# Graph layer on 8 cores: the second half of z moved behind tile 25's sum, other column splits for the last four tiles, and the output closed by VectorE in pairs of blocks

## The chip, the cores and the metric

One Trainium2 chip, all 8 of its cores, one launch. The cores don't talk to each other: each computes 512 of the 4096 output rows from its own inputs. The time of a run is the device time in microseconds of the slowest core.

## The reference

```
h    = relu(layernorm(x))                 # x: 4096 x 256, eps 1e-5, no affine
A    = adj + I                            # adj: 4096 x 4096 of zeros and ones, about 0.2% ones,
deg  = A.sum(axis=1)                      #      more of them among the low node numbers
dinv = where(deg > 0, rsqrt(deg), 0)
A    = dinv[:, None] * A * dinv[None, :]
H    = concat(h[:2048] @ weightr, h[2048:] @ weightd)
out  = x + leaky_relu(A @ H + bias, 0.01)
```

All in fp32.

## The kernel before

**Tiling.** A core owns 512 nodes (4 own tiles of 128) and has 28 tiles of other nodes. For each other tile it needs the degree of every node that touches an own node, which is the sum of that node's whole row of adj (4096 numbers). SyncE loads the own columns of adj, transposed (`adjT`, 8 transfers of 1 MB). VectorE finds in them which nodes are needed at all and writes an index list (`fetch`); GpSimd fetches the rows of those nodes with indirect DMAs into a ring of six slots of 128 x 4352 (`slots`). These fetches are most of the traffic.

**A tile of 0 to 23** arrives with its x row beside its adj row. ScalarE and VectorE share the sum of the row: ScalarE sums the first `ACT_COLS` = 2176 columns (line 274, with an accumulator), VectorE the rest, adding the left half of them to the right half in one instruction, so that 1920 columns are 960 elements (line 377). From mean, variance and degree come a scale per node (degree on VectorE, root on ScalarE, scale on VectorE), ScalarE scales the rectified row (line 295), and TensorE adds the tile to z, x-transposed times columns (line 618): tiles 0 to 13 to the first half of z, tiles 14 to 23 to the second.

**z to y.** `take_z(half)` is two VectorE multiplications of 128x512 out of PSUM by `dinv_row` (line 536); TensorE then multiplies z by the weights into the four y blocks (`weigh_first` after tile 15, `weigh_second` at the end). `weigh_second` waits for each of the two column blocks of the second z (`z_ready`).

**The last four tiles, 24 to 27** (`DIRECT`), are weighed ahead of time and wait in `direct` for one factor alone, that of their degree; TensorE then adds them straight into y (`add_direct`, line 684). Only their adj rows are fetched (`direct_rows`), the last tile's in three parts by columns (`LAST_PARTS`, `last0` to `last2`: 2048, 1280 and 768 columns), each with its own semaphore. ScalarE sums 1536 columns of tiles 24 to 26 and 768, 512 and 256 of the three parts; VectorE sums the rest. For each of them VectorE adds the two partial sums (line 450; line 482 for later parts), inverts (lines 455, 457), ScalarE takes the root (line 287), and VectorE makes and applies the factor (lines 465, 467, 470).

**Order.** Each engine runs a list written out by hand. At the end VectorE's is: sum, add, invert and scale of tile 24; `take_z(1)`; sum, add, invert and scale of 25; sum, add, invert of 26; sum of last part 0; scale of 26; the other parts; invert and scale of 27. ScalarE's is: sum of 24, root 24, sum 25, root 25, sum 26, sum of part 0, root 26, sums of parts 1 and 2, root 27. TensorE's is: `add_direct(0)`, `weigh_second`, `add_direct(1)` to `(3)`. The ring's fetches for these tiles are all issued before their sums begin, since a fetch waits only for the slot of the tile six before it.

**Close.** ScalarE copies each of the 4 y blocks out of PSUM as the last `add_direct` makes it (line 351), VectorE applies the leaky rectifier to each (line 599), and the residual `xs` is added by GpSimd for blocks 0 and 1 (line 262) and by VectorE for blocks 2 and 3 (line 603). SyncE sends blocks 0 and 1 as one transfer, then 2, then 3 (lines 214, 216, 218).

Of the kernel before, what the change touches and what calls it, by code (L numbers as in the profile page):

```python
# [11 lines left out]
ALU = mybir.AluOpType  # L12
# [8 lines left out]
OWN_TILES = OWN // P  # L21
# [17 lines left out]
LAGGING = 6  # L39
ACT_COLS = 2176  # L40
LAST_PARTS = [(0, 2048), (2048, 3328), (3328, 4096)]
DIRECT_ACT_COLS = 1536
LAST_ACT = [768, 512, 256]
DEG_ROW_AT = 2
OWN_DEGREES_AT = 4
OWN_ROOT_AT = 5
# [5 lines left out]
TAKE_FIRST_AT = 16  # L52
WEIGH_FIRST_AFTER = 15
SCALE_COLUMNS_AT = 17
POOL_BLOCKS = 2
EPS = 1e-5
SLOPE = 0.01
FLOOR = 2.0 ** -100
# [7 lines left out]
def build_program():  # L66
    nc = bacc.Bacc("TRN2", target_bir_lowering=False, num_devices=CORES)
# [12 lines left out]
    out = nc.dram_tensor("out", [P, OWN_TILES, C], F32, kind="ExternalOutput").ap()  # L80

    with ExitStack() as ctx:
# [6 lines left out]
        def sem(name):  # L89
            return ctx.enter_context(nc.semaphore(name))  # L90
# [3 lines left out]
        xs = sb("xs", [P, OWN_TILES, C])  # L94
# [56 lines left out]
        dve_step = sem("dve_step")  # L151
# [26 lines left out]
        direct_ready = sem("direct_ready")  # L178
        y_made = sem("y_made")
        y_copied = sem("y_copied")  # L180
        y_leaky = sem("y_leaky")
        y_ready_pool = sem("y_ready_pool")
        y_ready_dve = sem("y_ready_dve")
        out_done = sem("out_done")

        def x_rows(t):
# [5 lines left out]
        def arrived(t):  # L192
            return 16 * (t // RING + 1)
# [9 lines left out]
        @block.sync  # L203
        def _(sp):
            sp.dma_start(xs[:], x_own).then_inc(x_in, 16)
            sp.dma_start(direct[:], x_direct).then_inc(x_direct_in, 16)
            sp.dma_start(adjT[:, OTHERS:, :], own_columns).then_inc(own_columns_in, 16)
            for k in range(OTHER_CHUNKS):
                sp.dma_start(adjT[:, k * CHUNK:(k + 1) * CHUNK, :], other_columns[k]).then_inc(columns_in[k], 16)  # L209
            sp.dma_start(w_sb[:], weights).then_inc(consts_in, 16)  # L210
            sp.dma_start(bias_sb[:], bias).then_inc(consts_in, 16)

            sp.wait_ge(y_ready_pool, POOL_BLOCKS)
            sp.dma_start(out[:, 0:2, :], y_sb[:, 0:2, :]).then_inc(out_done, 16)
            sp.wait_ge(y_ready_dve, 1)
            sp.dma_start(out[:, 2:3, :], y_sb[:, 2:3, :]).then_inc(out_done, 16)
            sp.wait_ge(y_ready_dve, 2)
            sp.dma_start(out[:, 3:4, :], y_sb[:, 3:4, :]).then_inc(out_done, 16)
            sp.wait_ge(out_done, 16 * 3)

        @block.gpsimd
        def _(pool):
# [15 lines left out]
            for t in range(OTHERS):  # L238
# [15 lines left out]
                else:  # L254
                    for n, (a, b) in enumerate(LAST_PARTS):
                        nc.gpsimd.indirect_dma_start(  # L256
                            out=slots[:, t % RING, C + a:C + b], out_offset=None, in_=last_parts[n][:, :],
                            in_offset=at, bounds_check=P - 1, oob_is_err=False).then_inc(got_last[n], 16)

            for b in range(POOL_BLOCKS):  # L260
                pool.wait_ge(y_leaky, b + 1)
                nc.gpsimd.tensor_tensor(y_sb[:, b, :], y_sb[:, b, :], xs[:, b, :], ALU.add).then_inc(y_ready_pool, 1)  # L262

        @block.scalar
        def _(act):
# [88 lines left out]
        def _(dve):  # L354
            steps = [0]

            def mark(ins):
                ins.then_inc(dve_step, 1)
                steps[0] += 1
                return steps[0]  # L360
# [81 lines left out]
            def sum_direct(t):  # L442
                dve.wait_ge(got[t % RING], arrived(t))
                sum_columns(t, DIRECT_ACT_COLS, N, t)

            def add_direct_sums(t):
                one = slice(t, t + 1)
                dve.wait_ge(act_summed, t + 1)
                dve.wait_ge(dve_step, steps[0])
                step(nc.vector.scalar_tensor_tensor(out=degree[:, one], in0=sum_dve[:, one], scalar=1.0,  # L450
                                                    in1=sum_act[:, one], op0=ALU.add, op1=ALU.add))
# [75 lines left out]
            def take_z(half):  # L527
                dve.wait_ge(dinv_row_ready, 1)
                if half == 0:
                    dve.wait_ge(tile_added, HALF)  # L530
                else:
                    dve.wait_ge(first_weighed, 1)
                for k in range(KC):
                    if half == 1:
                        dve.wait_ge(second_made, k + 1)
                    nc.vector.tensor_tensor(z_sb[:, k], z_ps[:, half, k], dinv_row[:],  # L536
                                            ALU.mult).then_inc(z_ready[half], 1)
# [37 lines left out]

            for n in range(2):
                sum_direct(DIRECT[n])
                add_direct_sums(DIRECT[n])
                invert_direct(DIRECT[n])
                scale_direct(n)  # L580
                if n == 0:
                    take_z(1)
            sum_direct(DIRECT[2])
            add_direct_sums(DIRECT[2])
            invert_direct(DIRECT[2])
# [7 lines left out]
            invert_direct(LAST)  # L593
            scale_direct(3)

            for b in range(OWN_TILES):
                y = y_sb[:, b, :]
                dve.wait_ge(y_copied, b + 1)
                nc.vector.scalar_tensor_tensor(out=y, in0=y, scalar=SLOPE, in1=y, op0=ALU.mult,  # L599
                                               op1=ALU.max).then_inc(y_leaky, 1)  # L600
                if b >= POOL_BLOCKS:
                    dve.wait_ge(y_leaky, b + 1)
                    nc.vector.tensor_tensor(y, y, xs[:, b, :], ALU.add).then_inc(y_ready_dve, 1)  # L603

        @block.tensor
        def _(pe):
# [172 lines left out]
```

## Time and profile before

| | |
|---|---|
| time, median of 3 runs | 160.67 us (159.48 to 161.8) |
| the profiled execution, slowest core | 161.41 us |
| its span, first to last instruction, core 2 | 159.6 us |
| spans of the 8 cores | 154.4 to 159.6 us |
| busy on core 2: PE, PEld, DVE, ACT, POOL | 112.0, 48.9, 116.0, 86.0, 49.5 us |
| moved by DMA on core 2 | 45.74 MB, mean 287 GB/s |

The span counts from a core's first to its last instruction; the time of the execution is 1.8 us longer. Engines: PE is TensorE's matmul, PEld its weight load, DVE VectorE, ACT ScalarE, POOL GpSimd, SPq SyncE's queue. L274 is line 274 of the kernel before. In the timeline a row has its start, its length, engine, line, operation, output and input with their shapes, a count where several are merged, and in brackets how long the engine was idle before and what ended that.

### The profile page before, as it was taken

The page shows a single profiled execution, that of the slowest core. Times are in us where ns is not written, and L with a number is a line of the kernel's source. Part 1 is how long each engine was busy: PE and PEld are TensorE (multiplying, and loading weights), DVE is VectorE, ACT ScalarE, POOL GpSimd, SP SyncE. Part 2 cuts the span into 40 slices and gives each one's busy share as a digit, 9 for nine tenths or more (in the row PEclk, how much of TensorE's full clock was granted, in tenths as well). Part 3 has the DMA queues.
Part 4 walks back from the last instruction along what each step waited for, and adds up shares of the span by engine and source line. Part 5 has one row for each costly group of instructions (what it writes and reads, how often), then busy time and mean ns, then how long its engine had stood idle before and what let it go on. Part 6 is the DMA issues. An engine that isn't in the chain of part 4 may idle for free.

```text
span 159.6 us, 1269 instructions; the slowest of 8 cores (154.4 to 159.6 us)
## 1 busy us (share of the span) xinstructions
PE 112.0 (70%) x290; PEld 48.9 (31%) x290; DVE 116.0 (73%) x359; ACT 86.0 (54%) x120; POOL 49.5 (31%) x45
## 2 busy tenths in 40 slices
PE   0003999999924058478999459799999960999640
PEld 0000111112104022224456125254554420468430
DVE  0999977992977493999998147528989716778864
ACT  8993000001467392969995167841968716626340
POOL 8992000770222222206754222022153720000021
PEclk9999999999995558999999956999999996599999
DMA  5999999999999999996899999999999999952003
GB/s 182 225 298 312 327 335 329 325 353 319 321 336 327 327 336 336 306 314 210 277 303 312 314 336 340 340 332 340 345 322 348 328 347 324 298 213 92 5 0 131
DMA packets 6281, 45.74 MB, mean 287 GB/s; under 512 B 2252, under 2 KB 2509, under 8 KB 3207
## 3 DMA queue, kind: packets, MB, share of 16 engines
q0 software_dynamic: 4256, 35.18, 65.9%
q1 hardware_dynamic: 2018, 10.49, 20.9%
q14 instruction: 5, 0.04, 0.1%
q8 instruction: 2, 0.03, 0.1%
HBM read 71.83 MB, written 0.52 MB: 453 GB/s over the span
## 4 chain that ended last, share of the span: by engine, by line
DMA 59%; DVE 15%; ACT 11%; issue 7%; SPq 2%; POOL 2%; PE 2%; POOLq 0%; DVEq 0%
DMA slots<-table,fetch 32%; DMA adjT<-columns 14%; DMA slots<-last,fetch 13%; ACT slots L274 8%; DVE slots L377 2%; ACT g L295 2%; SPq L209 2%; POOL slots L256 1%; DVE own_rows L599 1%; DVE stats L391 1%; DVE g L383 1%; PE z_ps L618 1%; POOL slots L251 1%; DVE z_sb L536 1%; DVE own_rows L603 1%
## 5 line engine op out<-in xcount | busy, mean ns | idle before, releaser
L274 ACT ACTIVATE slots<-slots 128x2176 f32<-128x2176 f32 (+4 forms) x30 | 54.6, 1821 | 47.1 <-DMA slots<-table,fetch 45.4
L618 PE MATMUL z_ps<-adjT,g 128*128 128x512 f32 x96 | 49.5, 661 | 20.3 <-ACT g L295 20.3
L247 POOL DMA_INDIRECT slots<-table,fetch x24 | 27.5, 1146 | 71.3 <-ACT slots L274 36.9
L609 PE MATMUL deg_ps<-adjT,ones 128*1 128x512 f32 x64 | 30.4, 640 | 14.6 <-DMA adjT<-columns 14.6
L377 DVE SCALAR_TENSOR_TENSOR slots<-slots 128x960 f32<-128x960 f32 (+4 forms) x30 | 33.7, 1122 | 0.9 <-DMA slots<-direct_rows,fetch 0.8
L618 PEld LDWEIGHTS z_ps<-adjT,g 128*128 128x128 f32 x96 | 19.5, 212 | 44.5 <-ACT g L295 24.3
L391 DVE BATCH_NORM_STATS2 stats<-slots 128x6 f32<-128x256 f32 x24 | 10.2, 423 | 18.0 <-DMA slots<-table,fetch 17.8
L609 PEld LDWEIGHTS deg_ps<-adjT,ones 128*1 128x1 f32 x64 | 5.6, 88 | 38.6 <-issue 38.6
L368 DVE TENSOR_REDUCE most<-adjT 128x4 f32<-128x2048 f32 x7 | 16.0, 2281 | 1.8 <-DMA adjT<-columns 1.7
L295 ACT ACTIVATE g<-g,c 128x256 f32<-128x256 f32 x24 | 10.8, 498 | 5.1 <-DVE c L419 5.1
L269 ACT ACTIVATE slots<-ones 128x4352 f32<-128x4352 f32 x3 | 11.2, 3812 | 0.0
L235 POOL MEMSET slots<- 128x4352 f32 x3 | 11.0, 3714 | 0.0
L287 ACT ACTIVATE root<-inverse 128x2 f32<-128x2 f32 (+1 forms) x16 | 3.1, 196 | 14.2 <-DVE inverse L402 7.7
L262 POOL TENSOR_TENSOR own_rows<-own_rows,xs 128x256 f32<-128x256 f32 x2 | 1.8, 912 | 25.8 <-DVE own_rows L599 25.8
L383 DVE TENSOR_SCALAR g<-slots,meanvar 128x256 f32<-128x256 f32 x24 | 8.5, 353 | 0.9
L502 DVE TENSOR_SCALAR own_rows<-xs,meanvar 128x256 f32<-128x256 f32 x4 | 7.6, 1966 | 0.0
L640 PE MATMUL z_ps<-adjT,own_rows 128*128 128x512 f32 x16 | 7.5, 592 | 0.0
L536 DVE TENSOR_TENSOR z_sb<-z_ps,dinv_row 128x512 f32<-128x512 f32 x4 | 2.7, 689 | 6.0 <-PE z_ps L618 5.9
L500 DVE TENSOR_SCALAR own_in<-meanvar 128x4 f32<-128x4 f32 x1 | 6.8, 6790 | 0.0
L251 POOL DMA_INDIRECT slots<-direct_rows,fetch x3 | 4.2, 1394 | 7.8 <-ACT slots L274 7.2
L684 PE MATMUL y_ps<-direct,adjT 128*128 128x256 f32 x16 | 4.3, 388 | 2.7 <-DVE direct L470 2.7
L274 ACT ACTIVATION_READ_ACCUMULATOR slots<-slots 128x1 f32 x30 | 5.6, 187 | 0.0
(81 smaller groups left out, 111.8 us busy)
## 6 DMA issues: line engine op xcount, KB each, us to landing
adjT<-columns SPq DMA_DIRECT2D x7, 1024.0 KB, 18.4
adjT<-own_columns SPq DMA_DIRECT2D x1, 1024.0 KB, 9.1
xs<-x_own SPq DMA_DIRECT2D x1, 512.0 KB, 3.5
direct<-x_direct SPq DMA_DIRECT2D x1, 512.0 KB, 5.7
w_sb<-weights SPq DMA_DIRECT2D x1, 512.0 KB
slots<-table,fetch POOLq DMA_INDIRECT x24, 17.7
out<-own_rows SPq DMA_DIRECT2D x1, 256.0 KB, 2.1
out<-own_rows SPq DMA_DIRECT2D x2, 128.0 KB, 1.9
```

Source lines behind the costliest of these rows:

```text
L235: nc.gpsimd.memset(slots[:, s, :], 0.0).then_inc(slot_cleared[s], 1)
L247: nc.gpsimd.indirect_dma_start(out=slots[:, t % RING, :], out_offset=None, in_=table[:, :], in_offset=at, bounds_check=DIRECT[0] * P - 1, ...
L269: nc.scalar.activation(slots[:, s, :], ones[:, 0:1].broadcast_to([P, ROW]), ACT.Copy, scale=0.0).then_inc(slot_cleared[s], 1)
L274: nc.scalar.activation(cols, cols, ACT.Copy, accum_out=sum_act[:, at:at + 1]).then_inc(act_summed, 1)
L295: nc.scalar.activation(g[:, t % BUFS, :], g[:, t % BUFS, :], ACT.Copy, scale=c[:, t:t + 1]).then_inc(g_ready, 1)
L368: step(nc.vector.tensor_reduce(most[:, s], adjT[:, s, :], AX_X, ALU.max, apply_absolute_value=True))
L377: return mark(nc.vector.scalar_tensor_tensor(out=left, in0=left, scalar=0.0, in1=right, op0=ALU.add, op1=ALU.add, accum_out=sum_dve[:, at: ...
L383: return nc.vector.tensor_scalar(g[:, t % BUFS, :], x_rows(t), meanvar[:, t, 0:1], 0.0, ALU.subtract, ALU.max)
L391: read = mark(nc.vector.bn_stats(stats[:, t, :], x_rows(t)))
L502: ins = nc.vector.tensor_scalar(g_own[:, o, :], xs[:, o, :], meanvar[:, OTHERS + o, 0:1], 0.0, ALU.subtract, ALU.max)
L609: ins = pe.matmul(colsum_ps, ones[:, 0:1], adjT[:, t, :], start=(first and t == t0), stop=(last and t == t1 - 1))
L618: ins = pe.matmul(z_ps[:, half, k, :], g[:, t % BUFS, k * P:(k + 1) * P], adjT[:, t, :], start=first, stop=last)
```

## The change

Three edits. The second z is taken between the sum of tile 25 and the addition of its partial sums, not between the scale of tile 24 and the sum of tile 25. ScalarE sums 2176 columns of tiles 24 to 26 (before 1536) and 1024, 640 and 256 of the last tile's parts (before 768, 512 and 256); VectorE has the rest, so 960 elements (before 1280), and 512, 320 and 256 (before 640, 384 and 256). In the close GpSimd has no part: VectorE rectifies blocks 0 and 1, adds the residual to both in one instruction of 128x512, then does the same with 2 and 3, and SyncE sends two transfers of two blocks.

```diff
--- before.py
+++ after.py
@@ -39,8 +39,8 @@
 LAGGING = 6
 ACT_COLS = 2176
 LAST_PARTS = [(0, 2048), (2048, 3328), (3328, 4096)]
-DIRECT_ACT_COLS = 1536
-LAST_ACT = [768, 512, 256]
+DIRECT_ACT_COLS = 2176
+LAST_ACT = [1024, 640, 256]
 DEG_ROW_AT = 2
 OWN_DEGREES_AT = 4
 OWN_ROOT_AT = 5
@@ -52,7 +52,6 @@
 TAKE_FIRST_AT = 16
 WEIGH_FIRST_AFTER = 15
 SCALE_COLUMNS_AT = 17
-POOL_BLOCKS = 2
 EPS = 1e-5
 SLOPE = 0.01
 FLOOR = 2.0 ** -100
@@ -178,9 +177,7 @@
         direct_ready = sem("direct_ready")
         y_made = sem("y_made")
         y_copied = sem("y_copied")
-        y_leaky = sem("y_leaky")
-        y_ready_pool = sem("y_ready_pool")
-        y_ready_dve = sem("y_ready_dve")
+        y_ready = sem("y_ready")
         out_done = sem("out_done")
 
         def x_rows(t):
@@ -210,13 +207,10 @@
             sp.dma_start(w_sb[:], weights).then_inc(consts_in, 16)
             sp.dma_start(bias_sb[:], bias).then_inc(consts_in, 16)
 
-            sp.wait_ge(y_ready_pool, POOL_BLOCKS)
-            sp.dma_start(out[:, 0:2, :], y_sb[:, 0:2, :]).then_inc(out_done, 16)
-            sp.wait_ge(y_ready_dve, 1)
-            sp.dma_start(out[:, 2:3, :], y_sb[:, 2:3, :]).then_inc(out_done, 16)
-            sp.wait_ge(y_ready_dve, 2)
-            sp.dma_start(out[:, 3:4, :], y_sb[:, 3:4, :]).then_inc(out_done, 16)
-            sp.wait_ge(out_done, 16 * 3)
+            for h in range(2):
+                sp.wait_ge(y_ready, h + 1)
+                sp.dma_start(out[:, 2 * h:2 * h + 2, :], y_sb[:, 2 * h:2 * h + 2, :]).then_inc(out_done, 16)
+            sp.wait_ge(out_done, 16 * 2)
 
         @block.gpsimd
         def _(pool):
@@ -256,10 +250,6 @@
                         nc.gpsimd.indirect_dma_start(
                             out=slots[:, t % RING, C + a:C + b], out_offset=None, in_=last_parts[n][:, :],
                             in_offset=at, bounds_check=P - 1, oob_is_err=False).then_inc(got_last[n], 16)
-
-            for b in range(POOL_BLOCKS):
-                pool.wait_ge(y_leaky, b + 1)
-                nc.gpsimd.tensor_tensor(y_sb[:, b, :], y_sb[:, b, :], xs[:, b, :], ALU.add).then_inc(y_ready_pool, 1)
 
         @block.scalar
         def _(act):
@@ -575,11 +565,11 @@
 
             for n in range(2):
                 sum_direct(DIRECT[n])
+                if n == 1:
+                    take_z(1)
                 add_direct_sums(DIRECT[n])
                 invert_direct(DIRECT[n])
                 scale_direct(n)
-                if n == 0:
-                    take_z(1)
             sum_direct(DIRECT[2])
             add_direct_sums(DIRECT[2])
             invert_direct(DIRECT[2])
@@ -593,14 +583,14 @@
             invert_direct(LAST)
             scale_direct(3)
 
-            for b in range(OWN_TILES):
-                y = y_sb[:, b, :]
-                dve.wait_ge(y_copied, b + 1)
-                nc.vector.scalar_tensor_tensor(out=y, in0=y, scalar=SLOPE, in1=y, op0=ALU.mult,
-                                               op1=ALU.max).then_inc(y_leaky, 1)
-                if b >= POOL_BLOCKS:
-                    dve.wait_ge(y_leaky, b + 1)
-                    nc.vector.tensor_tensor(y, y, xs[:, b, :], ALU.add).then_inc(y_ready_dve, 1)
+            for h in range(2):
+                s = slice(2 * h, 2 * h + 2)
+                for b in (2 * h, 2 * h + 1):
+                    dve.wait_ge(y_copied, b + 1)
+                    leaky = mark(nc.vector.scalar_tensor_tensor(out=y_sb[:, b, :], in0=y_sb[:, b, :], scalar=SLOPE,
+                                                                in1=y_sb[:, b, :], op0=ALU.mult, op1=ALU.max))
+                dve.wait_ge(dve_step, leaky)
+                nc.vector.tensor_tensor(y_sb[:, s, :], y_sb[:, s, :], xs[:, s, :], ALU.add).then_inc(y_ready, 1)
 
         @block.tensor
         def _(pe):
```

## Rows read from the trace of the kernel before

**Rows 1.** Span and granted TensorE clock of each core.
```profile
core 0: 158.6 us, clock 0.898
core 1: 157.8 us, clock 0.913
core 2: 159.6 us, clock 0.914
core 3: 156.1 us, clock 0.903
```

**Rows 2.** Core 2, the chain that ended last: start us, us, what.
```profile
127.74 20.92 DMA slots<-last,fetch
```

**Rows 3.** Core 2, timeline of tiles 23 to 26: start us, us, engine, line, operation.
```profile
131.23 2.02 ACT L274 ACTIVATE slots<-slots 128x2176 f32<-128x2176 f32 x1 [3.29 <-DMA slots<-table,fetch]
131.58 1.14 DVE L377 SCALAR_TENSOR_TENSOR slots<-slots 128x960 f32<-128x960 f32 x1
...
137.39 0.16 DVE L450 SCALAR_TENSOR_TENSOR degree<-sum_dve,sum_act 128x1 f32<-128x1 f32 x1
...
139.06 1.48 ACT L274 ACTIVATE slots<-slots 128x1536 f32<-128x1536 f32 x1 [0.88 <-DMA slots<-direct_rows,fetch]
...
140.61 1.45 DVE L536 TENSOR_TENSOR z_sb<-z_ps,dinv_row 128x512 f32<-128x512 f32 x2 [1.37 <-PE z_ps L618]
...
142.90 1.03 PE L644 MATMUL y_ps<-w_sb,z_sb 128*128 128x256 f32 x4
...
143.57 0.16 DVE L450 SCALAR_TENSOR_TENSOR degree<-sum_dve,sum_act 128x1 f32<-128x1 f32 x1
...
145.34 1.49 DVE L377 SCALAR_TENSOR_TENSOR slots<-slots 128x1280 f32<-128x1280 f32 x1
```

**Rows 4.** Core 2, timeline of tile 27 in its three parts.
```profile
146.53 0.85 ACT L274 ACTIVATE slots<-slots 128x768 f32<-128x768 f32 x1 [0.62 <-DMA slots<-last,fetch]
...
146.94 0.16 DVE L450 SCALAR_TENSOR_TENSOR degree<-sum_dve,sum_act 128x1 f32<-128x1 f32 x1
...
147.52 0.81 DVE L377 SCALAR_TENSOR_TENSOR slots<-slots 128x640 f32<-128x640 f32 x1
...
147.89 0.63 ACT L274 ACTIVATE slots<-slots 128x512 f32<-128x512 f32 x1 [0.16 <-DMA slots<-last,fetch]
...
148.26 0.27 DVE L465 TENSOR_SCALAR square<-root,product 128x1 f32<-128x1 f32 x1
```

**Rows 5.** Core 2, timeline of the last add and the close.
```profile
152.94 1.10 PE L684 MATMUL y_ps<-direct,adjT 128*128 128x256 f32 x4 [1.53 <-DVE direct L470]
...
154.05 1.72 DVE L599 SCALAR_TENSOR_TENSOR own_rows<-own_rows 128x256 f32<-128x256 f32 x3 [1.26 <-ACT own_rows L351]
...
155.80 0.83 DVE L603 TENSOR_TENSOR own_rows<-own_rows,xs 128x256 f32<-128x256 f32 x1
...
156.55 0.41 DVE L599 SCALAR_TENSOR_TENSOR own_rows<-own_rows 128x256 f32<-128x256 f32 x1
...
157.45 0.33 SPq L218 DMA_DIRECT2D out<-own_rows  x1
```

**Rows 6.** The page, DMA issues: engine, count, KB each, us to landing.
```profile
out<-own_rows SPq DMA_DIRECT2D x1, 256.0 KB, 2.1
out<-own_rows SPq DMA_DIRECT2D x2, 128.0 KB, 1.9
```

**Rows 7.** Core 0, timeline: the second column block of the second z.
```profile
140.40 0.69 DVE L536 TENSOR_TENSOR z_sb<-z_ps,dinv_row 128x512 f32<-128x512 f32 x1 [0.50 <-PE z_ps L618]
```

**Rows 8.** Core 0, one microsecond: busy of PE, PEld, DVE, ACT, POOL; PEclk, DMA, GB/s.
```profile
146.00:147.00 1.00, 1.00 (x6) 0.76 (x5) 0.93 (x6) 0.45 (x2) 0.00 (x0) 1.00 0.00 0
```

**Rows 9.** Core 1, timeline: the first part of tile 27.
```profile
145.19 0.84 ACT L274 ACTIVATE slots<-slots 128x768 f32<-128x768 f32 x1 [0.55 <-DMA slots<-last,fetch]
...
145.25 0.81 DVE L377 SCALAR_TENSOR_TENSOR slots<-slots 128x640 f32<-128x640 f32 x1
```

**Rows 10.** Core 3, timeline: the last add.
```profile
148.43 2.05 PE L684 MATMUL y_ps<-direct,adjT 128*128 128x256 f32 x4 [0.91 <-DVE direct L470]
```

## The prediction, made before the changed kernel was run

> **What bounds the kernel now.** I read the spans first. The time is that of the slowest core, and in the profiled execution that is core 2 with 159.6 us, ahead of core 0 with 158.6 and core 1 with 157.8 [rows 1]. An edit counts only as far as it helps whichever core is last, so I follow core 2 to its end and look at the others for what may overtake it.
>
> The chain of waits of core 2 says what kind of end this is: its longest late piece is the transfer of tile 27's last part, issued at 127.74 and shown as released 20.92 us later [rows 2]. Nothing in the change is ahead of that issue, so no transfer arrives earlier or later than before. All the change can take away lies behind the arrivals. How far behind is in the timeline of the tail, in two parts.
>
> Tiles 24 to 26 [rows 3]. VectorE waited 1.37 us for TensorE before `take_z(1)` at 140.61, though tile 25 had landed at 139.06, when ScalarE began on it. So VectorE reached tile 25 only at about 142, its partial sums were added at 143.57, and it summed tile 26 at 145.34. It was a backlog of VectorE, made of an idle wait and of 1.45 us of z behind it.
>
> Tile 27 [rows 4]. Its first part landed at 146.53, which ended an idle time of ScalarE. VectorE came to it at 147.52, 1.0 us late. Its second part landed at 147.89. So on core 2 at most about 1 us of backlog is left at the place where the transfers hold the core; what is saved before 146.53 beyond that is waited away.
>
> **Part 1, the z moved.** I redo core 2's timeline with the new order and splits together, since they interact. Prices: ScalarE 2176 columns 2.02 us, 1536 columns 1.48, so 0.54 more per tile, or 0.21 per 256 columns; VectorE 960 elements 1.14, 1280 elements 1.49, so 0.35 less, or 0.07 per 64 elements [rows 3]. An accumulator is read behind each sum, about 0.1 us before the next instruction (145.34 and 1.49 against the addition at 146.94) [rows 3, 4].
> - Tile 24: both engines began together, so the addition now waits for ScalarE: 137.39 becomes 137.93. VectorE was free at 139.24 (140.61 less its idle 1.37), now at 139.78.
> - Tile 25 is in by then. VectorE sums it to 140.92, and takes z, which was ready at 140.61. z starts 0.31 later than before and ends at 142.37. TensorE begins `weigh_second` with the first column block only at 142.90 [rows 3], behind `add_direct(0)`, and that block is ready at 141.65: the delay is hidden, with 1.2 us to spare.
> - The partial sums of tile 25 are added at 142.4, before 143.57, so 1.17 earlier. ScalarE, which began at 139.06, is done at 141.2 and does not hold it.
> - From that addition to the sum of tile 26 it was 1.77 us [rows 3]; so 26 begins at 144.17 and its addition is at 145.4, before 146.94: 1.5 earlier. ScalarE reaches it at 143.2 and ends at 145.3, just in time.
> - Inverting took 0.58 (146.94 to 147.52) [rows 4]: VectorE is ready for tile 27 at 146.0, and waits until 146.53. 0.5 of the 1.5 us is lost there.
>
> New wait: `take_z(1)` now stands behind the arrival of tile 25. Queued behind it is all of VectorE's tail, and TensorE's `weigh_second`. A late tile 25 is no new harm to the end, since tiles 26 and 27, which come behind it, would then hold the core too.
>
> **Part 2, the splits of tile 27.** The first part now takes ScalarE 0.85 + 0.21 = 1.06 us from 146.53, with the accumulator to 147.7, and VectorE 0.67, to 147.2. The root of tile 26 is queued behind ScalarE's sum; before, VectorE's 0.81 from 147.52 was the later. With 0.2 us for the root the scale of 26, before at 148.26, begins at 147.93: 0.33 earlier. So of the 1.0 us that was left, two thirds go to ScalarE's longer piece. Behind it VectorE's second part is 64 elements shorter, 0.07 us. ScalarE's second part runs from 147.95 to 148.7, its third to 149.2, both before VectorE asks for them. The last add of TensorE, before at 152.94 [rows 5], moves by -0.33 - 0.07 = **-0.4 us**. All other steps from 148.26 to there keep their length.
>
> **Part 3, the close.** Before: rectifying began 1.11 us after the last add's start, three blocks took 1.72 though one by itself, the fourth, took 0.41: the third ran beside GpSimd; the residual of block 2 then took 0.83, and the last transfer was issued at 157.45, 4.51 us after the add's start [rows 5]. After: 1.11, two rectifiers of 0.41 with gaps 0.86, one pair add, two rectifiers 0.86, one pair add, 0.03 to issue. The trace has no 128x512 VectorE operation out of SBUF. Its nearest row is z's, two of 128x512 out of PSUM in 1.45 us, so 0.72 [rows 3]; two single residuals of 0.83 bound it from above at 1.66, if the slow ones were not GpSimd's doing. I take 0.72, as GpSimd is idle then. Sum 4.30, which is **-0.21 us** (+1.7 us at the upper bound). The wait for the step in front of each pair add has behind it only the next blocks; it costs some 0.02 us each, taken in the gaps.
>
> The last transfer is now of 256 KB and not 128. From issue to landing the 256 KB one took 2.1 us and the two of 128 KB 1.9 in the median [rows 6], and the last of them must have used all of 159.6 - 157.45 = 2.15. I take 0, with -0.2 and +0.4 as ends. The page DMA: Bandwidth & Descriptors of the Trainium skill (section Anatomy of one DMA) gives 2.0 us plus bytes over 436 GB/s, by which the last transfer would be 0.3 us longer (estimate). By that the close would be 0.1 us slower than before and the sum below -0.3.
>
> **Sum on core 2:** -0.4 - 0.21 = -0.6, so a span of 159.0 and an execution of 161.41 - 0.6 = 160.8. The others: core 0 gains more (below) and core 1 about nothing, 157.8, so core 2 stays the last. The profiled execution was 0.74 above the median of 160.67; I take the same difference off the median: **160.1 us**.
>
> **Rivals.**
> (a) *ScalarE takes the gain.* On core 1 the first part of tile 27 landed at 145.19 after ScalarE had been idle 0.55 us, and VectorE began at 145.25 [rows 9]: there is no backlog to remove. ScalarE's 0.54 more for tile 26 fill that idle time exactly, its first part costs 0.21 more with the root behind it, VectorE's second part gives 0.07 back, and the close 0.21: -0.07. If the slowest core of most executions is such a one, the time is 160.6. For it: transfers are random, and a core is last because they came late. Against it: the last two cores of this execution, 2 and 0, both had the backlog. The Trainium skill's page ScalarE: Activation LUTs (Rules for kernel authors) says to use VectorE for additions and not ScalarE. Here one more column costs ScalarE 0.84 ns and saves VectorE 0.55 [rows 3].
> (b) *The backlog was the whole end.* On core 0, VectorE waited for both column blocks of z, the second until 140.40 [rows 7], and by 146 no transfer was running [rows 8]. There the sum of tile 25 goes into the wait, 1.49 + 0.11 = 1.6 us, tile 26 is 0.35 shorter, tile 27 0.07 and the close 0.21: -2.2, in all 156.4. If the slowest cores are like that, the median is 160.67 - 2.2 = 158.5. Against it: the next core in this execution, core 2, can give only 0.6.
> (c) *Slower: the last add falls into TensorE's lower clock.* On core 3 it began at 148.43, and its first four matmuls took 2.05 us, 1.10 on core 2 [rows 5, 10]. From there to the end of the span core 3 took 7.7 us and core 2 6.7 [rows 1, 5, 10]: the price is 1.0 us, on the path. It decides once TensorE idles longer before the last two adds than on core 2 (1.53 us before the last). The change brings `add_direct(1)` forward but not tile 27 on a core of kind (a), so TensorE may idle longer there and such a core may tip: 160.6 + 1.0 = 161.6. Against it: on core 2 the idle time before tile 26's add shrinks, as its scale comes 0.33 earlier.
> (d) *The pair add does not pay:* with 1.66 us for each pair the close is 1.7 us longer, which less the 0.4 in front gives 161.9. Nothing in the trace speaks for it but the 0.83, and that ran beside GpSimd.
>
> **How the numbers follow.** Forecast 0.5, (a) 0.22, (b) 0.12, (c) 0.1, (d) 0.02, anything else 0.04. 2% of this kernel is 3.2 us, about what a measurement of it can tell from no change; the three runs alone spread over 2.3. Faster than 157.4 needs (b) and more: 0.05. Slower than 163.9 is more than (c) and (d) give by themselves: 0.03. The range takes in (b) at the low end and (c) at the high end: 158.5 to 161.7; it is mostly other cores and transfers than those of one execution, less the terms of the sum.
>
> **What would show it.** Right: with the same arrivals, the sum of tile 25 lies ahead of z on every core, the partial sums of 25 are added about 0.05 us behind z, ScalarE's sums of 24 to 26 take 2.0 us, VectorE waits for tile 27's first part, and that tile's root comes behind ScalarE's 1.06 us sum. The last add starts to the last issue: 4.3 us. The pair adds are 0.7 us and the last landing about 2.1. Wrong: the pair adds over 0.85, `weigh_second` waiting for z on the slowest core, or ScalarE's accumulator as the releaser of tile 26's addition by more than 0.1 us. The forecast itself fails if the slowest core is of another kind than core 2, or if transfers of tiles 24 to 27 land at other times for a reason I don't see.

## The result, and the profile after

| | before | changed |
|---|---|---|
| median of 20 runs each, us | 161.08 | 159.73 |
| ratio | | 0.9937 (95% interval 0.9908 to 0.9965) |
| the same kernel again, another chip, 12 runs beside 34, us | 158.6 | 158.11 |
| ratio | | 0.9971 (0.9937 to 1.0004) |
| profiled execution: time, span of the slowest core, us | 161.41, 159.6 | 161.32, 159.5 |

The ratios leave out runs disturbed by a lower clock on one die, which the medians hold, so they are not the medians' quotients. The change makes the kernel faster by about half a per cent: 1.0 us in the first comparison (0.6 to 1.5), 0.5 in the second (-0.1 to 1.0). The second interval reaches no change at all. The chips differ by up to 3.5 us for the same kernel (medians of the kernel before: 161.96 on that of e1 to e4, 158.46 on that of e5 to e8), so only ratios are compared below. The two profiled executions end at almost the same time; what they show is where in the tail the cores stand.

The spans of the cores after, to be read against [rows 1]:

```profile
core 1: 156.0 us, clock 0.930
core 2: 159.5 us, clock 0.933
core 3: 157.0 us, clock 0.941
```

Core 2 is the last again. Over the runs behind the ratios it was so in 15 of 19 of the changed kernel, and in 7 of 8, 20 of 27 and 26 of 32 of the kernel before on three chips; on the kernel before core 6 came next, with 8 of the other 14. The forecast rested on core 2, and it is core 2 that decides in about four runs of five.

The timeline of core 2 after, tiles 24 to 26, answers to [rows 3]:

```profile
135.58 2.00 ACT L264 ACTIVATE slots<-slots 128x2176 f32<-128x2176 f32 x1
...
137.71 0.16 DVE L440 SCALAR_TENSOR_TENSOR degree<-sum_dve,sum_act 128x1 f32<-128x1 f32 x1 [1.30 <-ACT slots L264]
...
139.48 1.15 DVE L367 SCALAR_TENSOR_TENSOR slots<-slots 128x960 f32<-128x960 f32 x1
...
140.56 1.28 DVE L526 TENSOR_TENSOR z_sb<-z_ps,dinv_row 128x512 f32<-128x512 f32 x2
...
141.76 0.15 DVE L440 SCALAR_TENSOR_TENSOR degree<-sum_dve,sum_act 128x1 f32<-128x1 f32 x1
...
141.99 1.03 PE L634 MATMUL y_ps<-w_sb,z_sb 128*128 128x256 f32 x4
...
144.70 2.02 ACT L264 ACTIVATE slots<-slots 128x2176 f32<-128x2176 f32 x1 [2.16 <-DMA slots<-direct_rows,fetch]
144.70 1.16 DVE L367 SCALAR_TENSOR_TENSOR slots<-slots 128x960 f32<-128x960 f32 x1 [1.10 <-DMA slots<-direct_rows,fetch]
...
146.62 0.19 ACT L264 ACTIVATION_READ_ACCUMULATOR slots<-slots 128x1 f32 x1
...
146.84 0.16 DVE L440 SCALAR_TENSOR_TENSOR degree<-sum_dve,sum_act 128x1 f32<-128x1 f32 x1 [0.97 <-ACT slots L264]
```

Three things are to be seen. The idle wait in front of z is gone: VectorE sums tile 25 at 139.48, z follows at 140.56, and tile 25's partial sums are added at 141.76, 1.2 us behind z's start and not 3.0 as before (140.61 to 143.57). `weigh_second` (L634) begins at 141.99 without a wait for z. And behind ScalarE there is a new wait: tile 26 landed at 144.70, both engines began on it at once, and VectorE, done in 1.16 us, stood idle 0.97 us until ScalarE's 2.02 were over. The same wait of 1.30 us stands ahead of tile 24's addition in that trace.

Tile 27 and the close, which answer to [rows 4, 5]:

```profile
146.89 1.06 ACT L264 ACTIVATE slots<-slots 128x1024 f32<-128x1024 f32 x1
...
147.42 0.68 DVE L367 SCALAR_TENSOR_TENSOR slots<-slots 128x512 f32<-128x512 f32 x1
...
147.95 0.19 ACT L277 ACTIVATE root<-inverse 128x1 f32<-128x1 f32 x1
...
152.78 1.10 PE L674 MATMUL y_ps<-direct,adjT 128*128 128x256 f32 x4 [1.47 <-DVE direct L460]
...
154.79 0.69 DVE L593 TENSOR_TENSOR own_rows<-own_rows,xs 128x512 f32<-128x512 f32 x1
155.40 0.76 DVE L590 SCALAR_TENSOR_TENSOR own_rows<-own_rows 128x256 f32<-128x256 f32 x2
155.51 1.74 SPq L212 DMA_DIRECT2D out<-own_rows  x2
156.19 0.69 DVE L593 TENSOR_TENSOR own_rows<-own_rows,xs 128x512 f32<-128x512 f32 x1
```

ScalarE's read of its accumulator for tile 26 ended at 146.81, and the first part of tile 27 follows at 146.89: of the 0.62 us that ScalarE had idled there before [rows 4], 0.08 are left. The part begins 2.19 us behind tile 26's landing, and with ScalarE's old share it begins 2.21 behind it (e4 below: 143.34 to 145.55), so the transfer still sets when ScalarE begins on it. The longer sum of tile 26 goes almost wholly into time that ScalarE had idle. VectorE begins its own share at 147.42 without a wait. In the close VectorE's pair adds take 0.69 us each and the issue of the second transfer ends at 155.51 + 1.74 = 157.25. An issue takes 0.33 us [rows 5], so this one begins at 156.92, 4.1 us behind the last add's start at 152.78. GpSimd has no row in the close. The page has for the output one line where [rows 6] had two:

```profile
out<-own_rows SPq DMA_DIRECT2D x2, 256.0 KB, 2.1
```

**A measure that does not depend on when the transfers land.** Executions differ by 1 to 3 us in the arrivals. So for each core of each profile I take the start of the last factor's application (the last row of L470 before, L460 after) less the end of the last stretch of 0.15 us in which the DMA engines were busy with the fetches. On core 2 before, that stretch is:

```profile
148.05:148.20 0.15, 0.15 (x1) 0.00 (x0) 0.15 (x1) 0.15 (x1) 0.00 (x0) 1.00 0.10 41
148.20:148.35 0.15, 0.04 (x1) 0.00 (x0) 0.15 (x3) 0.15 (x1) 0.00 (x0) 1.00 0.00 0
```

so the lag is 152.38 - 148.2, which is 4.2 us (4.14 on the grid used for the table). Each value of the table is good to 0.15.

| kernel | lag on cores 0 to 7, us | core 2 |
|---|---|---|
| before | 5.64 3.50 4.14 3.10 3.24 4.29 3.24 3.24 | 4.14 |
| changed | 3.69 3.69 3.69 3.24 3.28 3.99 3.34 3.40 | 3.69 |
| e1, z moved only | 3.54 3.54 3.54 3.24 3.24 3.69 3.24 3.24 | 3.54 |
| e2, splits only | 3.39 3.63 3.69 3.34 3.39 4.75 3.39 3.39 | 3.69 |
| e3, close only | 5.05 3.43 5.04 3.69 3.25 3.70 4.61 3.09 | 5.04 |
| e4, z and close, old splits | 3.54 3.54 3.48 3.24 3.24 3.69 3.24 3.24 | 3.48 |
| e10, as e4, new splits for tile 27 | 3.69 3.25 3.69 3.39 3.39 3.85 3.40 3.40 | 3.69 |
| e12, changed, again | 3.69 3.70 3.69 3.39 3.39 3.69 3.40 3.24 | 3.69 |

Two floors stand out: 3.24 us with the old splits and, but for the scatter of the grid, 3.39 with the new ones on cores 3, 4, 6 and 7, where the arrivals hold the core. Counted from the end of the last packet itself they are 3.03 to 3.10 (e1, e4) and 3.18 to 3.25 (changed, e10, e12), so the 0.15 between them is not of the grid. Cores 0, 1, 2 and 5 have floors of their own, 3.5 to 3.7 in e1 and e4. What lies above is backlog, up to about 2 us of it before.

### The profile page after: what moved, and what is told of

Same layout as the page of the kernel before. It is cut to its first block, busy times and chain, and to the rows that moved or that the text cites. A ratio compares the mean times of both kernels' runs of the same rounds, so it can differ in the third digit from the quotient of the medians.

```text
span 159.5 us, 1266 instructions; the slowest of 8 cores (154.0 to 159.5 us)
## 1 busy us (share of the span) xinstructions
PE 109.4 (69%) x290; PEld 47.6 (30%) x290; DVE 113.7 (71%) x359; ACT 88.0 (55%) x120; POOL 47.3 (30%) x43
## 4 chain that ended last, share of the span: by engine, by line
DMA 60%; DVE 13%; ACT 12%; issue 6%; PE 2%; POOL 2%; SPq 2%; POOLq 0%; DVEq 0%
DMA slots<-table,fetch 32%; DMA slots<-last,fetch 14%; DMA adjT<-columns 14%; ACT slots L264 8%; ACT g L285 2%; DVE slots L367 2%; SPq L206 1%; PE z_ps L608 1%; POOL slots L241 1%; DVE own_rows L590 1%; DVE stats L381 1%; DVE g L373 1%; DVE own_rows L593 1%; POOL slots L245 1%; DVE z_sb L526 1%
## 5 line engine op out<-in xcount | busy, mean ns | idle before, releaser
L264 ACT ACTIVATE slots<-slots 128x2176 f32<-128x2176 f32 (+3 forms) x30 | 56.6, 1886 | 47.4 <-DMA slots<-table,fetch 44.9
L608 PE MATMUL z_ps<-adjT,g 128*128 128x512 f32 x96 | 48.5, 650 | 21.2 <-ACT g L285 21.2
L241 POOL DMA_INDIRECT slots<-table,fetch x24 | 28.0, 1166 | 70.4 <-ACT slots L264 33.4
L599 PE MATMUL deg_ps<-adjT,ones 128*1 128x512 f32 x64 | 29.8, 629 | 14.4 <-DMA adjT<-columns 14.4
L367 DVE SCALAR_TENSOR_TENSOR slots<-slots 128x960 f32<-128x960 f32 (+3 forms) x30 | 32.5, 1082 | 1.7 <-DMA slots<-direct_rows,fetch 1.6
L665 PE MATMUL list_ps<-w_sb,relu_turned 128*128 128x256 f32 x16 | 4.6, 416 | 1.7 <-ACT relu_turned L293 1.7
```

The lines of the kernel that those rows point to most:

```text
L241: nc.gpsimd.indirect_dma_start(out=slots[:, t % RING, :], out_offset=None, in_=table[:, :], in_offset=at, bounds_check=DIRECT[0] * P - 1, ...
L264: nc.scalar.activation(cols, cols, ACT.Copy, accum_out=sum_act[:, at:at + 1]).then_inc(act_summed, 1)
L367: return mark(nc.vector.scalar_tensor_tensor(out=left, in0=left, scalar=0.0, in1=right, op0=ALU.add, op1=ALU.add, accum_out=sum_dve[:, at: ...
L599: ins = pe.matmul(colsum_ps, ones[:, 0:1], adjT[:, t, :], start=(first and t == t0), stop=(last and t == t1 - 1))
L608: ins = pe.matmul(z_ps[:, half, k, :], g[:, t % BUFS, k * P:(k + 1) * P], adjT[:, t, :], start=first, stop=last)
```

## The experiments

All ratios are against the kernel before on the same chip. e1 to e4 shared one chip, e5 to e8 a second, e9 to e12 a third.

**e1: z moved only.**

```diff
                 sum_direct(DIRECT[n])
+                if n == 1:
+                    take_z(1)
                 add_direct_sums(DIRECT[n])
                 invert_direct(DIRECT[n])
                 scale_direct(n)
-                if n == 0:
-                    take_z(1)
```

> Only the second z is moved behind the sum of tile 25; splits and close as before. Theory of the prediction (the backlog of VectorE at tile 25 was the loss on core 2): 0.3 to 1.0 us off, the time ratio to before 0.994 to 0.998, and on cores that wait for z the addition of tile 25's sums comes some 1.5 us earlier. Rival (the splits are needed for it, since VectorE's share is the longer): ratio 1.00, the first part of tile 27 still reached late by VectorE.

Ratio 0.9968 (0.9923 to 1.0014). The ratio lies in the range expected, but its interval takes in the rival's 1.00. The table says more: on core 2 the lag went from 4.14 to 3.54, and nowhere is it above 3.7. The addition for tile 25 is 1.2 us behind z's start:

```profile
139.05 1.48 DVE L377 SCALAR_TENSOR_TENSOR slots<-slots 128x1280 f32<-128x1280 f32 x1
...
140.46 1.28 DVE L536 TENSOR_TENSOR z_sb<-z_ps,dinv_row 128x512 f32<-128x512 f32 x2
...
141.66 0.15 DVE L450 SCALAR_TENSOR_TENSOR degree<-sum_dve,sum_act 128x1 f32<-128x1 f32 x1
...
143.96 1.49 ACT L274 ACTIVATE slots<-slots 128x1536 f32<-128x1536 f32 x1 [1.52 <-DMA slots<-direct_rows,fetch]
143.96 1.49 DVE L377 SCALAR_TENSOR_TENSOR slots<-slots 128x1280 f32<-128x1280 f32 x1 [0.46 <-DMA slots<-direct_rows,fetch]
...
146.14 0.84 ACT L274 ACTIVATE slots<-slots 128x768 f32<-128x768 f32 x1 [0.61 <-DMA slots<-last,fetch]
146.15 0.82 DVE L377 SCALAR_TENSOR_TENSOR slots<-slots 128x640 f32<-128x640 f32 x1
```

VectorE has its old, longer share here (1.49 us) and yet is ready for the first part of tile 27 when it lands: it begins at 146.15, 0.01 us behind ScalarE, which had waited 0.61 us for the part. The rival was wrong: the splits are not needed to clear the backlog.

**e2: splits only.**

```diff
-DIRECT_ACT_COLS = 1536
-LAST_ACT = [768, 512, 256]
+DIRECT_ACT_COLS = 2176
+LAST_ACT = [1024, 640, 256]
```

> Only the column splits are changed (2176; 1024, 640, 256). Theory of the prediction: ScalarE takes back what VectorE gives; VectorE waits 0.5 to 1.0 us for ScalarE at tiles 24 to 26, ratio 0.998 to 1.003. Rival (the splits are the gain): ratio 0.995 or less, the addition of tile 26's sums earlier after its arrival than in the kernel before (1.61 us on cores where it had to wait for the transfer).

Ratio 0.9979 (0.9936 to 1.0023), which parts neither from the other. ScalarE is waited for as expected, 0.3 to 1.0 us at tile 26 on seven cores, and where both engines had to wait for that tile its sums are added 2.14 us behind its arrival and not 1.61: the rival was wrong there. Core 2 had a lag of 3.69, the floor of the new splits and better than before, so with VectorE's shorter share part of the backlog goes too; but core 5 kept one of 4.75. On the cores held by arrivals the lag is 3.34 to 3.39 and not 3.24.

**e3: close only.** The three hunks of the change at the close, with z and the splits of before.

> Only the close is changed. Theory of the prediction: from the start of the last add to the last issue 4.3 instead of 4.51 us and the same landing, so 0.2 us off. Rival (the larger last transfer gives it back): the last issue comes 0.2 to 0.4 us earlier, the last landing takes 0.3 to 0.4 us longer (2.1 against 1.7), and from the last add to the end of the span it stays 6.6 to 6.7 us. Ratio 0.998 to 1.001 for both: the profile decides.

Ratio 0.9981 (0.9919 to 1.0043). The ratio fits both. The rival was nearly right: it had the issue 0.2 to 0.4 us earlier, the landing 0.3 to 0.4 longer and the end where it was. From the profile of its core 2:

```profile
153.53 1.10 PE L674 MATMUL y_ps<-direct,adjT 128*128 128x256 f32 x4 [1.54 <-DVE direct L460]
...
156.26 1.74 SPq L212 DMA_DIRECT2D out<-own_rows  x2
156.93 0.69 DVE L593 TENSOR_TENSOR own_rows<-own_rows,xs 128x512 f32<-128x512 f32 x1
```

The last residual ends at 157.62, 4.1 us behind the add's start at 153.53, so the last issue comes 0.4 us earlier than the 4.51 of before. But the last transfer of before, of 128 KB, landed in 1.7 us, as its own row says (the DMA issues of core 2 before from 157.3 us on), and the two of 256 KB land in 2.0.

```profile
out<-own_rows SPq DMA_DIRECT2D x1, 128.0 KB, 1.7
```

From the last add's start to the end of the span it is 160.1 - 153.5 = 6.6 us, before 159.6 - 152.9 = 6.7. In the median over cores whose last add ran at the full clock it is 6.55 against 6.65: 0.1 us off. The lags of this kernel show at the same time how common the backlog is: cores 0, 2 and 6 at 4.6 to 5.05.

**e4: the changed kernel with the splits of before.**

```diff
-DIRECT_ACT_COLS = 2176
-LAST_ACT = [1024, 640, 256]
+DIRECT_ACT_COLS = 1536
+LAST_ACT = [768, 512, 256]
```

> The changed kernel with the splits of before (1536; 768, 512, 256); z moved and the new close stay. Theory of the prediction: the splits give core 2 about 0.1 us and cost a core without backlog 0.1: within 0.2 us of the changed kernel, ratio to before 0.993 to 0.998. Rival (ScalarE is now the bound at tiles 24 to 26): VectorE's wait of 0.97 us for ScalarE goes, the addition of tile 26's sums is 1.6 instead of 2.1 us behind its arrival, and the time is 0.3 to 0.6 us below the changed kernel, ratio 0.990 to 0.993.

Ratio 0.9936 (0.9891 to 0.9981), median 160.32 us. In the profile of core 2 VectorE doesn't wait for ScalarE at tile 26:

```profile
143.34 1.49 DVE L367 SCALAR_TENSOR_TENSOR slots<-slots 128x1280 f32<-128x1280 f32 x1 [0.21 <-DMA slots<-direct_rows,fetch]
...
144.95 0.16 DVE L440 SCALAR_TENSOR_TENSOR degree<-sum_dve,sum_act 128x1 f32<-128x1 f32 x1
...
145.55 0.84 ACT L264 ACTIVATE slots<-slots 128x768 f32<-128x768 f32 x1 [0.63 <-DMA slots<-last,fetch]
145.55 0.83 DVE L367 SCALAR_TENSOR_TENSOR slots<-slots 128x640 f32<-128x640 f32 x1
```

From tile 26's arrival to the addition it is 1.61 us, in the changed kernel 2.14. But only 0.15 to 0.2 us of the 0.5 arrive in the lag: ScalarE has 0.63 us idle before the first part of tile 27 lands at 145.55, and its longer sum of tile 26 fits in there. The rival had the wait right and its price too high: the ratio is 0.9936 and not 0.990 to 0.993.

**e10: new splits for the last tile only.**

```diff
-LAST_ACT = [768, 512, 256]
+LAST_ACT = [1024, 640, 256]
```

> Kernel of e4 with the changed kernel's splits for the parts of the last tile only (1024, 640, 256); tiles 24 to 26 keep 1536. By the prediction's prices the last factor comes 0.14 us later than in e4 where the first part is waited for (3.33 instead of 3.19 us after the last transfer) and up to 0.1 us earlier where VectorE is behind. If the 2176 columns of tile 26 are what costs, it stays at 3.2. Ratio to before within 0.002 of e4 either way.

Ratio 0.9939 (0.9904 to 0.9974). The lag is 3.39 on cores 3, 4, 6 and 7, as with all the new splits, and not 3.24. So what the splits cost where arrivals hold the core is the last tile's 1024 columns, with the root of tile 26 queued behind them. Tiles 24 to 26 cost nothing measurable there, and nothing on core 2 either, whose lag is 3.69 in both.

**e5: root and scale of tile 26 ahead of the last tile's first part**, on top of e4.

```diff
 # ScalarE                      # VectorE
-sum_last(0)                   -sum_last(0)
 direct_roots(2)                scale_direct(2)
+sum_last(0)                   +sum_last(0)
```

> Kernel of e4 (z moved, new close, splits of before) with root and scale of tile 26 ahead of the sum of the last tile's first part on both engines. If ScalarE's sum in front of that root holds the tail on cores without backlog, the last factor is applied 0.25 us earlier after the last transfer than in e4 (3.0 instead of 3.2 to 3.4 us). Rival (TensorE's clock): TensorE then idles some 2.5 us and not 1.5 before the last add, more cores run that add at the lower clock, and the 0.25 us come back as 1 us on those: ratio to before 1.000 or above.

Ratio 0.9989 (0.9948 to 1.003): no gain over the kernel before can be seen. On cores 3, 4, 6 and 7 the lag fell to 2.94 to 3.09, as expected. On core 2, the one that counts, it rose to 4.59. From the addition for tile 26 to the last factor it is 5.88 us on every core in that kernel, before 5.43 on the backlogged ones: VectorE waits for the root, and its part of the last tile, already in, is summed behind the scale. And on core 3 the last add ran at the lower clock after an idle time of 2.48 us, its first four matmuls in 1.70 us and not 1.10:

```profile
147.46 1.70 PE L674 MATMUL y_ps<-direct,adjT 128*128 128x256 f32 x4 [2.48 <-DVE direct L460]
```

Cores 4 and 7 fell too, with granted clocks of 0.59 and 0.66 over that add. Cores 0, 1 and 6 had the same 2.48 us of idle time and kept the full clock. The rival had both the longer idle time and the falls; the rise of the lag on core 2 was in neither account, and core 2 kept its clock.

**e7: matmuls in TensorE's idle time**, on top of e4.

```diff
             for n in range(1, len(DIRECT)):
+                for _ in range((0, 0, 2, 3)[n]):
+                    pe.matmul(turned_block, ident[:], w_sb[:, 1, 0, :], start=True, stop=True)
                 add_direct(n)
```

> Kernel of e4 with five matmuls of 128x256 added, two ahead of the add of tile 26 and three ahead of that of tile 27, into a PSUM block that nothing reads: they fill TensorE's idle time and change no result. If the idle time is what lets the last add fall to the lower clock, no core shows its last four-block add in the lower clock (first four matmuls 1.10 us, never 1.5 to 2.05), at no cost to others, as 0.43 us each fit the idle time of 1.2 to 2.8 us: ratio to before 0.985 to 0.993. Rival: the falls go by what lies before, some cores still show them, ratio as e4 (0.9936) or worse.

Ratio 0.9968 (0.9933 to 1.0004), where 0.985 to 0.993 was expected, and no better than e4. No last add ran at the lower clock. That idle time is what lets it fall is likely, but not shown: four of the twelve profiles without added matmuls (e1, e6, e11, e12) have no such add either. And the added matmuls do not fit everywhere. On core 3 of that profile `add_direct(1)` began late, at 143.11, and the added ones stood in the way:

```profile
145.70 1.03 PE L674 MATMUL y_ps<-direct,adjT 128*128 128x256 f32 x4
146.56 1.03 PE L674 MATMUL z_ps<-direct,adjT 128*128 128x256 f32 x4
147.43 1.46 PE L706 MATMUL deg_ps<-w_sb,ident 128*128 128x256 f32 x6
148.72 1.03 PE L674 MATMUL y_ps<-direct,adjT 128*128 128x256 f32 x4
```

The factor for the last add was being applied at 147.14; the add began at 148.72, 1.0 us later than it could have. On core 2, the one that is mostly last, they did the same on a smaller scale, and its last add began 1.03 us behind its factor, where it is 0.56 without them (152.38 to 152.94 before):

```profile
148.66 0.41 DVE L460 TENSOR_SCALAR direct<-direct,square,root 128x256 f32<-128x256 f32 x1
...
149.69 1.03 PE L674 MATMUL y_ps<-direct,adjT 128*128 128x256 f32 x4
```

What the clock costs on one core, the filling costs on another.

**e9: both, the early scale and seven such matmuls.**

> Kernel of e5 (root and scale of tile 26 early) with added matmuls that nothing reads, two ahead of the add of tile 26 and five ahead of that of tile 27, where TensorE idled 2.5 us. If both readings hold, the last factor is applied 2.94 us after the last transfer, as in e5, and no core runs the last add at the lower clock, as in e7: ratio to before 0.988 to 0.995, 0.2 to 0.5 us below the changed kernel. Rival: the early scale only helps cores that are not last, ratio 0.995 to 0.999.

Ratio 0.998 (0.9952 to 1.0009). Both faults add up: lags of 4.0 to 4.4 on cores 0, 2, 4, 5 and 6, 2.74 to 2.94 on cores 3 and 7, and on core 2 the last add 1.05 us later than its factor allowed. No last add ran at the lower clock. The rival was right.

**e6, e8 and e11: how the close is cut**, all on top of e4. The code is shortened here.

```diff
 # e6, on VectorE and SyncE; e11 has (slice(0, 2), slice(2, 3), slice(3, 4))
-for h in range(2): s = slice(2 * h, 2 * h + 2)
+for h, s in enumerate((slice(0, 3), slice(3, 4))):
 # e8: the second pair in two transfers, one from ScalarE's queue
+sp.dma_start(out[:, 2:3, :], y_sb[:, 2:3, :])
+act.dma_start(out[:, 3:4, :], y_sb[:, 3:4, :])
```

> Kernel of e4 with the output closed in a group of three blocks and one of a single block, so that the last transfer is 128 KB again. If the size of the last transfer took back the gain of the close: last issue 4.2 us behind the last add's start (4.13 in e4), landing 1.7 and not 2.1 us, from the last add's start to the end of the span 6.3 us (6.56 in e4, 6.65 before). Rival (the landing depends on what is queued just before, not on the size): 6.6 to 6.7 us.

> Kernel of e4 with the last pair sent as two transfers of 128 KB, block 2 from SyncE and block 3 from ScalarE's queue at the same moment. If the 0.4 us that the last landing grew by are its bytes, two at once land no sooner than one of 256 KB: 2.0 to 2.1 us, the close 6.5 to 6.6 us. Rival (it is the size of one transfer): both land in 1.7 us and the close is 6.2 us.

> Kernel of e4 with VectorE closing in groups of two, one and one block, so that the transfers are those of before (256, 128, 128 KB) and only GpSimd is gone. Last issue about 4.3 us behind the last add. If a 128 KB transfer close behind another of 128 KB lands in 1.7 us, the close is 6.4 to 6.5 us and beats the pairs (6.56); if the landing is bound to the transfers ahead of it, 6.6 us as before.

| kernel | last issue behind the last add | landing of the last | last add to end of span, median |
|---|---|---|---|
| before | 4.52 | 1.74 | 6.65 |
| pairs (changed, e4) | 4.12 | 2.05 | 6.56 |
| e6, 3 + 1 | 4.22 | 1.96 | 6.56 |
| e8, pair in two queues | 4.12 | 2.15 | 6.66 |
| e11, 2 + 1 + 1 | 4.31 | 1.71 | 6.41 |

All three are medians over the cores of a profile, the last over those whose last add ran at the full clock. From the landing to the end of the span it is another 0.4 us.

Ratios: e6 0.9956 (0.9925 to 0.9987), e8 0.9957 (0.9923 to 0.9992), e11 0.9934 (0.9902 to 0.9966). The three intervals overlap one another and that of e4 (0.9891 to 0.9981), so the table decides and not the times. e6 had 128 KB last and yet no landing in 1.7 us, so the size alone is not what decides; its rival was nearly right, and e8 shows that two at once gain nothing. The landings of the output, from the DMA issues of e6 and e8:

```profile
out<-own_rows SPq DMA_DIRECT2D x1, 384.0 KB, 2.5
out<-own_rows SPq DMA_DIRECT2D x1, 128.0 KB, 2.0
```

```profile
out<-own_rows SPq DMA_DIRECT2D x1, 256.0 KB, 2.1
out<-own_rows SPq DMA_DIRECT2D x1, 128.0 KB, 1.9
out<-own_rows ACTq DMA_DIRECT2D x1, 128.0 KB, 2.1
```

In e11, with 128 KB behind 128 KB as before, it is 1.7 again, and half of the issue's lead is kept (4.31 against 4.52): the issues of e11's core 2 end at 152.69 + 1.92 = 154.61, and the span at 156.4.

```profile
149.97 1.10 PE L674 MATMUL y_ps<-direct,adjT 128*128 128x256 f32 x4 [1.53 <-DVE direct L461]
...
152.69 1.92 SPq L213 DMA_DIRECT2D out<-own_rows  x3
...
153.83 0.42 DVE L593 TENSOR_TENSOR own_rows<-own_rows,xs 128x256 f32<-128x256 f32 x1
```

**e12: the changed kernel again**, beside e9 to e11.

> The changed kernel once more, on the chip and beside the runs of e9 to e11: ratio to before 0.991 to 0.997 as measured first; the last factor 3.3 to 3.7 us after the last transfer on most cores, and in some of them the last add at the lower clock.

Ratio 0.9971 (0.9937 to 1.0004), 158.11 us; e10 had 157.47 and e11 157.45 on that chip. No core of its profile had the last add at the lower clock, so the last point of its expectation missed, and the ratio lies just outside the 0.991 to 0.997 expected. The intervals of e11 and e12 overlap: that e11 beats the changed kernel is what the profiles' terms add up to (0.15 from the splits, 0.15 from the close), and not shown by the run times.

## Why the prediction was right, and where its steps were not

**The end that bounds.** The prediction put the end behind arrivals that don't move, with VectorE's backlog on core 2 on top. Core 2 is the last in most runs, and the lag of core 2 fell.

**The step before the last add, -0.4 us.** The lag of core 2 fell from 4.14 to 3.69, -0.45, on both profiles of the changed kernel. How well that fits -0.4 is in part luck: the backlog differs between executions, and with the same order and splits core 2 stood at 4.14 in one profile and at 5.04 in another (e3). Inside it stand two terms of opposite sign that I had not kept apart: z moved alone gives -0.6 (e1), and with z moved the splits give 0.15 to 0.2 back (e1 and e4 against the changed kernel). I saw that "two thirds go to ScalarE's longer piece" and didn't draw the conclusion that the old splits would have been better. Splits alone clear part of the backlog too (e2), so the two edits mostly buy the same thing.

**Two of its own signs failed.** It named ScalarE's accumulator as the releaser of tile 26's addition by more than 0.1 us as a sign of being wrong. That is what happened, by 0.97 us on core 2 and by 0.5 to 1.0 on every core of both profiles of the changed kernel. In its working tile 26 was in long before VectorE came to it, and ScalarE ended "just in time". In the profiles both engines wait for the tile, or nearly so, and then the 2.02 us of one stand against the 1.16 of the other. And VectorE, which was to wait for tile 27's first part, never does. The forecast survives both, since 0.54 us of the wait fall into time that ScalarE had idle before that part, and the end pays only the 0.15 of the last tile's splits (e10). This was priced in rival (a) and not in the sum for core 2.

**z behind tile 25's sum costs TensorE nothing:** so on core 2. On core 3, where tile 25 landed late, `weigh_second` did wait 1.25 us for z; its last factor had the floor's lag all the same, as the prediction argued.

```profile
139.30 1.28 DVE L526 TENSOR_TENSOR z_sb<-z_ps,dinv_row 128x512 f32<-128x512 f32 x2
...
140.04 1.13 PE L634 MATMUL y_ps<-w_sb,z_sb 128*128 128x256 f32 x4 [1.25 <-DVE z_sb L526]
```

**The close, -0.21: the mis-sized term.** It measured -0.1. Its parts were both off. The last issue came at 4.1 us and not 4.30: VectorE's next instruction starts while the one before is still shown running (154.79 + 0.69 against 155.40), and the pair add was 0.69 and not 0.72. And the landing, which I took as unchanged, grew from 1.74 to 2.05 in the median, and to 2.2 on core 2 of the first profile. So -0.4 of the issue and +0.3 of the landing make the -0.1. I had put the whole 2.15 from the last issue to the end of the span down to the landing. The median of 1.9 over two transfers [rows 6] already spoke against that: one of them was shorter, and it was the last, with some 0.4 us of the program's end behind it. The Trainium skill's page DMA: Bandwidth & Descriptors (section Anatomy of one DMA) gives 2.0 us plus bytes over 436 GB/s for transfers that GpSimd issues, which makes 0.3 us more for 256 KB than for 128 (estimate). For these, issued by SyncE, the difference was 0.3 between before and after, nearer to it than my 0, though 0.1 against e6's 1.96; and in all they took some 0.55 us less than the page's 2.3 and 2.6 (estimates).

**The sum** was -0.6; the terms as measured make -0.45 - 0.1 = -0.55. The time of 160.1 us came out at 159.73, but two misses offset each other there: the median before was 161.08 over 20 runs and not the 160.67 of the first three, and the fall was larger than 0.6. The first comparison gave -1.0 with an interval from -1.5 to -0.56, the second -0.5. A core with a larger backlog gains more, as the table has it: without the moved z and with the old splits, six of the sixteen cores profiled had lags from 4.1 to 5.6, with z moved (changed, e1, e4, e12) none of 32 above 4.0. That executions with such a core 2 (5.04 in e3) carry the rest of the first comparison is likely, but not shown.

**The rivals.** (a) was right as a mechanism: where arrivals hold the core the new splits cost 0.15 us, priced at 0.14, and VectorE waits 0.97 us for ScalarE. It was wrong as an account of the slowest core. (b), a backlog to the very end, was there on core 0 before (5.64) and went by 2.0 us, but that core was rarely the last. (c), the lower clock, does happen: on core 6 of the changed kernel TensorE idled 2.79 us, then the add of tile 26 and the first half of the last one ran at a granted clock of 0.50, which is 1.2 GHz:

```profile
140.00:145.00 5.00, 3.96 (x19) 3.15 (x17) 2.86 (x11) 2.81 (x3) 0.00 (x0) 1.00 0.40 168
146.75:152.00 5.25, 5.25 (x12) 4.01 (x13) 2.90 (x14) 1.08 (x4) 0.00 (x0) 0.50 0.00 0
```

Its first four matmuls of the last add took 1.94 us, and the end came 8.0 us behind the factor and not 7.1. But the idle time right before an add does not settle it, as 2.48 us of it did on three cores of e5 and not on three others, and on core 2 it happened in none of fourteen profiles. (d) is refuted: the pair add takes 0.69 us without GpSimd beside it. The trace of the kernel before could have told: its residual for block 3, with GpSimd done, took half of the 0.83 of block 2.

```profile
157.00 0.42 DVE L603 TENSOR_TENSOR own_rows<-own_rows,xs 128x256 f32<-128x256 f32 x1
```

## What to carry to other kernels

When two edits relieve the same backlog, cost each of them with the other one in place: the second may only add its own price, as the larger ScalarE share did here. Behind arrivals that don't move, compare kernels by the lag from the last transfer to the last dependent step, core by core; it shows 0.15 us where the run times show 0.5 at best. For the end of a kernel, take the landing of the very last transfer from its own row and not from what is left of the span.

## What the runs showed of the hardware that was not expected

- The last output transfer landed in 1.7 us in the median where it was 128 KB behind another of 128 KB (before, e11), in 2.0 behind one of 384 KB (e6), in 2.15 at the same moment as another (e8) and in 2.05 with 256 KB of its own (changed, e4). What decides between them is open.
- The last add ran at TensorE's lower clock, wholly or in part (granted clock over it 0.50 to 0.97), on one to three cores (1, 3, 4, 6 or 7) in 8 of the 12 profiles without added matmuls, and on none of 16 cores with them.
